# One pre-norm decoder layer on one core: the layer norm scaling of the next tile moves from VectorE to ScalarE in the cross and FFN passes

## The chip, the cores and the metric

The kernel runs on one core of a Trainium2 chip. The metric is the device time of one execution in microseconds (us). Engines are named as in the profile: PE is TensorE, PEld its weight loads, DVE is VectorE, ACT is ScalarE, POOL is GpSimd, SP is SyncE, which issues the DMAs.

## The reference

The input `x` has 16 sequences of 256 rows of 512 numbers. Three blocks follow one another, each with a layer norm without learned scale in front and a residual sum behind:

```
x = x + attention(layernorm(x))                 # RWKV-like time mixing, cumulative sums, 1024 inner channels
x = x + cross(layernorm(x), ctx, ctx, fside)    # one head: softmax((Q K^T + fside) / sqrt(32)) V, then Wo
x = x + ffn(layernorm(x))                       # sigmoid(xr Wr) * (relu(xk Wk)^2 Wv), xr and xk mix a row with the row before
layernorm(x) = (x - mean(x)) / sqrt(var(x) + 1e-5)
```

All of it is in float32.

## The kernel before

The kernel makes three passes over all rows, `attention_pass`, `cross_pass` and `ffn_pass`, each with its intermediate result in device memory. A pass goes over 8 tiles of two sequences, 512 rows; a tile is held in SBUF as 128 partitions by 4 pieces (`SUB`) by 512. Each engine has its own program, written out by hand, with a loop over the tiles (`over_tiles`: the first tile and the last ones stand outside the loop); engines wait for one another by semaphores that count. The order of the work on an engine is the order in its program, and a wait holds up whatever stands behind it on that engine.

Every matrix product is made in three parts, from a high part and a rest of both factors (`three`, lines 70 to 82), so that for each operand ScalarE makes the high part (`..._hi`, a copy with rounding) and VectorE or GpSimd the rest (`..._lo`, a subtraction). TensorE waits for the rest.

The layer norm of a tile is made ahead of its use. VectorE takes `bn_stats` and `bn_aggr` of the four pieces (`statistics`, `aggregate`), which give mean and variance in `mv`. GpSimd makes `rstd` from the variance (`rstd_of`: an addition and a power on 128x4). VectorE then scales the tile in place in `xin` (`normalise`: line 1333 in the cross pass, line 1732 in the FFN pass), four operations on 128x512, (x - mean) x rstd. TensorE transposes the scaled tile (`turn`: line 988 in the cross pass, line 1595 in the FFN pass), when the semaphore `normed` has counted all four.

*Cross pass.* While tile i is worked on, tile i+2 is scaled and turned. TensorE's program of a tile is: `scores` (4), `query` of tile i+1 (0, 1), `turn_probs`, `query` (2, 3), `context` 0 and 1, then for each of 4 chunks c: `output(c)`, `context(c+2)` while there is one, `turn(i+2, c)`. `output(c)` waits for `b_pc_lo` of chunk c, which VectorE makes (`pc_rest`) after ScalarE's copy (`pc_high`). On VectorE the scaling stands between `pc_rest(0)` and `pc_rest(1)`, the row products with `k_or_row` (`row_products`, line 1342) behind `pc_rest(1)`. On ScalarE the stretch is `q_high(2)`, `context_high(1)`, `context_high(2)`, `q_high(3)`, `context_high(3)`, `pc_high(0)`. GpSimd makes `rstd`, then the rests of the context, then adds the output bias. At the start of the pass tiles 0 and 1 are scaled outside the loop.

*FFN pass.* Tile i+1 is scaled and turned while tile i is worked on. TensorE: `receptance` (4), then `key(c)` and `turn(i+1, c)` for 4 chunks, then `value` (4). `key(1)` waits for `cap(3)` of the gate on VectorE (line 1752), which stands behind the scaling there. ScalarE makes the sigmoid's reciprocal of the gate from `exp`, `ln`, `exp` (`exp_r`, `first_reciprocal`); its first logarithm of a piece waits until GpSimd has added the residual of the tile before (`add`, line 1844), which stands behind `rstd_of` there.

The input of a later tile is loaded into the one buffer `xin` when all four turns of the tile before are done; loads and stores are issued by SyncE in the order of its own program.

Of the kernel before, what the change touches and what calls it, by code (L numbers as in the profile page):

```python
# [20 lines left out]
P = 128  # L21
# [33 lines left out]
def is_first(i):  # L55
    return isinstance(i, int) and i == 0
# [49 lines left out]
class Shared:  # L106
# [20 lines left out]
    def __init__(self, nc, ctx):  # L127
# [24 lines left out]
        self.stats, self.mv = sb("stats", [P, SUB, 6]), sb("mv", [P, SUB, 2])  # L152
        self.rstd, self.half, self.eps = sb("rstd", [P, SUB]), sb("half", [P, SUB]), sb("eps", [P, SUB])
        self.x1_stored, self.x2_stored = (ctx.enter_context(nc.semaphore(n)) for n in ("x1_stored", "x2_stored"))

# [689 lines left out]
def cross_pass(nc, sh, x1, ctx_in, ctx_t, fside, x2, ffn):  # L845
# [9 lines left out]
    with ExitStack() as ctx:  # L855
# [3 lines left out]
        def sem(name):  # L859
# [36 lines left out]
            sem(n) for n in ("veps_done", "rstd_done", "bo_added", "cxlo_done", "ctlo_done"))  # L896
        fwhi_done = sem("fwhi_done")

# [241 lines left out]
        def _(act):  # L1140
            sc = nc.scalar

            def x_high(i, k):
                wait(act, turned, i * KC + k + 1)
                sc.activation(xt_hi[:, k, :], turn_bank(i, k)[:, :], ACT.Copy).then_inc(xhi_done, 1)
# [58 lines left out]
            for n in range(KC):  # L1204
                fold_high(n)
            for k in range(KC):
                context_high(0, k)
# [4 lines left out]
            for c in range(KC):  # L1212
                q_high(0, c)
                context_high2(0, c)
            for k in range(KC):
                x_high(1, k)

            def body(i):
# [9 lines left out]
                if ahead:  # L1228
                    context_high(i + 1, 0)
                    q_high(i + 1, 2)  # L1230
                    context_high(i + 1, 1)
                    context_high(i + 1, 2)
                    q_high(i + 1, 3)
                    context_high(i + 1, 3)
                for c in range(KC):
# [23 lines left out]
        def _(dve):  # L1259
# [69 lines left out]

            def normalise(i):  # L1330
                wait(dve, rstd_done, i + 1)
                for s in range(SUB):
                    ve.tensor_scalar(xin[:, s, :], xin[:, s, :], mv[:, s, 0:1], rstd[:, s:s + 1],
                                     ALU.subtract, ALU.mult).then_inc(normed, 1)

            def row_products(i, subs=range(SUB)):
# [43 lines left out]
            for n in range(KC):  # L1380
                fold_rest(n)
            normalise(0)
            row_products(0)
# [12 lines left out]
            q_rest(0, 3)  # L1396
            normalise(1)
            row_products(1, (0, 1))

            def body(i):  # L1400
# [24 lines left out]
                for c in range(KC):  # L1425
                    pc_rest(i, c)
                    if c == 0 and ahead:
                        normalise(i + 2)
                    if c == 1 and two_ahead:
                        row_products(i + 2)  # L1430
                    if c >= 2 and two_ahead:
                        x_rest(i + 2, c - 2)
                    if not ahead and c:
                        if c == 1:
                            mix_ffn(0)
                        mix_ffn(c)
                        mixed_rest_ffn(c - 1)
# [13 lines left out]
        def _(pool):  # L1451
            gp = nc.gpsimd

            def rstd_of(i):
                wait(pool, mv_done, i * SUB + SUB)
                wait(pool, normed, i * SUB)
                gp.tensor_tensor(rstd[:, :], mv[:, :, 1], eps[:, :], ALU.add).then_inc(veps_done, 1)
                wait(pool, veps_done, i + 1)
                gp.tensor_tensor(rstd[:, :], rstd[:, :], half[:, :], ALU.pow).then_inc(rstd_done, 1)

# [54 lines left out]
def ffn_pass(nc, sh, x2, x3):  # L1515
# [4 lines left out]
    with ExitStack() as ctx:  # L1520
# [32 lines left out]
        st_done = sh.ffn_stats  # L1553
        mv_done, normed, veps_done, rstd_done = (sem(n) for n in ("mv_done", "normed", "veps_done", "rstd_done"))

# [100 lines left out]
        def _(act):  # L1656
            sc = nc.scalar

            def leave(i, k):
                wait(act, turned, i * KC + k + 1)  # L1660
# [36 lines left out]
            def body(i):  # L1697
                for s in range(SUB):
                    exp_r(i, s)
                    if s:  # L1700
                        first_reciprocal(i, s - 1)
                for c in range(KC):
                    relu_square(i, c)
# [12 lines left out]
        def _(dve):  # L1716
# [7 lines left out]
            def aggregate():  # L1724

                for s in range(SUB):
                    ve.bn_aggr(mv[:, s, :], stats[:, s, :]).then_inc(mv_done, 1)  # L1727

            def normalise(i):
                wait(dve, rstd_done, i)  # L1730
                for s in range(SUB):
                    ve.tensor_scalar(xin[:, s, :], xin[:, s, :], mv[:, s, 0:1], rstd[:, s:s + 1],  # L1732
                                     ALU.subtract, ALU.mult).then_inc(normed, 1)

# [47 lines left out]
            for k in range(KC):  # L1782
                mix("k", 0, k)
            normalise(1)

            def body(i):
                ahead = not is_last(i)
                for s in range(SUB):
                    if s >= 2 or not is_first(i):
                        cap(i, s)  # L1790
                    if s == 1 and ahead and not is_first(i):
                        aggregate()
                    if s == 2 and ahead and not is_first(i):
                        normalise(i + 1)
                    if s >= 2:
# [23 lines left out]
        def _(pool):  # L1819
            gp = nc.gpsimd  # L1820

            def rstd_of(i):
                wait(pool, mv_done, i * SUB)
                wait(pool, normed, (i - 1) * SUB)
                gp.tensor_tensor(rstd[:, :], mv[:, :, 1], eps[:, :], ALU.add).then_inc(veps_done, 1)
                wait(pool, veps_done, i)
                gp.tensor_tensor(rstd[:, :], rstd[:, :], half[:, :], ALU.pow).then_inc(rstd_done, 1)

# [108 lines left out]
```

## Time and profile before

| | before |
|---|---|
| three runs | 1625.69, 1631.31, 1631.98 us, median 1631.31 |
| profiled execution | span 1628.7 us from first to last instruction; what lies around the span is not listed |
| mean granted clock of TensorE | 0.950 of full speed |
| PE busy | 1418.3 us (87%) |
| PEld busy | 1137.8 us (70%) |
| DVE busy | 1399.1 us (86%) |
| ACT busy | 701.9 us (43%) |
| POOL busy | 819.5 us (50%) |
| chain of waits that ended last | reaches back to 1331.88 us: PE 14%, DVE 3% of the span |

Busy times are shares of the whole span. The cross pass takes about 994 to 1331 us, the FFN pass the rest. A tile of the cross pass takes 38.0 us inside the loop and a tile of the FFN pass 37.0 us. Matmuls overlap, and their ends are modelled, so the start of one against the start of the next tells more than their durations.

### The profile page before, as it was taken

To read this page: it belongs to the slowest core of one execution; us is meant where nothing else is said; L and a number is where in the kernel's file an instruction comes from. 1 tells how busy PE (TensorE), PEld (TensorE's weight loads), DVE (VectorE), ACT (ScalarE), POOL (GpSimd) and SP (SyncE) were. 2 spreads that over 40 slices of the span, in tenths; PEclk is the share of its full clock that TensorE was granted. 3 is DMA by queue.
4 is the path that set the end of the run, shared out by engine and by line. 5 is a ranking of instruction groups with operands and counts; after the bars stand their busy time and mean duration, and the time that the engine had idled before them with its cause. 6 is when DMAs were issued, how large, how long until landed. Compare 5 with 4: busy or idle time off the path is not lost. (4 is left out here: it accounts for less than half of the span.)

```text
span 1628.7 us, 19271 instructions
## 1 busy us (share of the span) xinstructions
PE 1418.3 (87%) x6330; PEld 1137.8 (70%) x6330; DVE 1399.1 (86%) x1886; ACT 701.9 (43%) x1269; POOL 819.5 (50%) x568
## 2 busy tenths in 40 slices
PE   6778888878878887977987978899999889999998
PEld 5556667656657766756766757788888767777776
DVE  7999999998999989989999998876677677788884
ACT  4443433444434443443434443333343535555553
POOL 4575456455455455545555465444444644445443
PEclk9989999999989989999989998999999999999999
DMA  5211100100100100100001304544444321222212
GB/s 165 61 52 53 52 0 26 52 0 26 52 0 26 52 13 13 52 26 26 26 1 52 136 1 143 194 142 142 142 158 165 116 90 42 90 102 78 102 52 78
DMA packets 54522, 113.75 MB, mean 70 GB/s; under 512 B 2768, under 2 KB 7120, under 8 KB 52560
## 3 DMA queue, kind: packets, MB, share of 16 engines
q1 hardware_dynamic: 54480, 113.22, 19.7%
q8 instruction: 22, 0.36, 0.1%
q14 instruction: 20, 0.16, 0.0%
HBM read 88.05 MB, written 25.17 MB: 70 GB/s over the span
## 5 line engine op out<-in xcount | busy, mean ns | idle before, releaser
L477 ACT ACTIVATE a_rc<-a_dd 128x512 f32<-128x512 f32 x64 | 40.4, 632 | 415.6 <-DVE a_dd L602 415.5
L783 POOL TENSOR_TENSOR a_euv<-a_eu,a_vv 128x512 f32<-128x512 f32 x64 | 110.6, 1728 | 207.3 <-DVE a_eu L577 159.9
L785 POOL TENSOR_TENSOR a_ss<-a_ss,a_eu 128x512 f32<-128x512 f32 x64 | 136.0, 2126 | 121.7 <-DVE a_ss L588 121.7
L374 PE MATMUL bank<-a_wo_hi,a_y_hi 128*128 128x512 f32 x256 | 111.6, 436 | 53.6 <-DVE xres L643 30.3
L793 POOL TENSOR_TENSOR a_dd<-a_dd,a_rc 128x512 f32<-128x512 f32 x64 | 84.6, 1322 | 119.7 <-ACT a_rc L479 119.6
L79 PE MATMUL bank<-a_xt_hi,a_wv_hi 128*128 128x512 f32 x224 | 93.6, 418 | 33.6 <-ACT a_uv L453 33.6
L374 PE MATMUL bank<-a_wo_lo,a_y_hi 128*128 128x512 f32 x256 | 108.9, 425 | 0.0
L374 PE MATMUL bank<-a_wo_hi,a_y_lo 128*128 128x512 f32 x256 | 108.3, 423 | 0.0
L374 PEld LDWEIGHTS bank<-a_wo_hi,a_y_hi 128*128 128x128 f32 x256 | 52.6, 206 | 73.6 <-issue 39.9
L79 PE MATMUL bank<-a_xt_hi,a_wk_hi 128*128 128x512 f32 x224 | 91.4, 408 | 12.0 <-DVE a_wk_lo L542 12.0
L602 DVE TENSOR_TENSOR a_dd<-a_rt,a_ss 128x512 f32<-128x512 f32 x64 | 94.6, 1478 | 2.3
L562 DVE SCALAR_TENSOR_TENSOR a_vv<-a_uv 128x512 f32<-128x512 f32 x64 | 65.6, 1024 | 32.1 <-ACT a_uv L453 31.6
L788 POOL TENSOR_TENSOR a_sv<-a_sv,a_euv 128x512 f32<-128x512 f32 x64 | 92.1, 1439 | 0.0
L81 PE MATMUL bank<-a_xt_hi,a_wv_lo 128*128 128x512 f32 x224 | 92.0, 411 | 0.0
L80 PE MATMUL bank<-a_xt_lo,a_wv_hi 128*128 128x512 f32 x224 | 91.6, 409 | 0.0
L617 DVE TENSOR_TENSOR a_y_lo<-a_yy,a_y_hi 128x512 fp32r<-128x512 f32 x64 | 89.9, 1404 | 0.7
L80 PE MATMUL bank<-a_xt_lo,a_wk_hi 128*128 128x512 f32 x224 | 90.1, 402 | 0.0
L1468 POOL TENSOR_TENSOR b_cx_lo<-b_cx,b_cx_hi 128x512 fp32r<-128x512 f32 x32 | 40.6, 1299 | 98.4 <-ACT b_cx_hi L1160 98.4
L81 PE MATMUL bank<-a_xt_hi,a_wk_lo 128*128 128x512 f32 x224 | 90.0, 402 | 0.0
L79 PE MATMUL bank<-a_xt_hi,a_wr_hi 128*128 128x512 f32 x224 | 87.6, 391 | 0.0
L81 PE MATMUL bank<-a_xt_hi,a_wr_lo 128*128 128x512 f32 x224 | 87.4, 390 | 0.0
L80 PE MATMUL bank<-a_xt_lo,a_wr_hi 128*128 128x512 f32 x224 | 87.2, 389 | 0.0
(245 smaller groups left out, 4716.8 us busy)
## 6 DMA issues: line engine op xcount, KB each, us to landing
xres<-in_x SPq DMA_DIRECT2D x8, 1024.0 KB, 5.3
x_after_attention<-xres SPq DMA_DIRECT2D x8, 1024.0 KB, 4.3
xin<-x_after_attention SPq DMA_DIRECT2D x8, 1024.0 KB, 5.6
b_ct<-in_ctx_t SPq DMA_DIRECT2D x8, 1024.0 KB, 4.9
b_cx<-in_ctx SPq DMA_DIRECT2D x8, 1024.0 KB, 7.9
xres<-x_after_attention SPq DMA_DIRECT2D x8, 1024.0 KB, 5.6
x_after_cross<-xres SPq DMA_DIRECT2D x8, 1024.0 KB, 4.3
xin<-x_after_cross SPq DMA_DIRECT2D x8, 1024.0 KB, 5.5
```

Of the source, the lines that this page charges most:

```text
L79: pe.matmul(out, ah, bh, start=(j == 0), stop=False)
L80: pe.matmul(out, ah, bl, start=False, stop=False)
L81: last = pe.matmul(out, al, bh, start=False, stop=(j == n - 1))
L374: last = te.matmul(acc[s][:, :], a[:, c % 2, t], b[:, c, :], start=(c == 0 and a is y_hi and b is wo_hi), stop=(c == HC - 1 and a is y_lo))
L562: ve.scalar_tensor_tensor(out=out[:, :, :], in0=u[m][:, :, 2:], scalar=(1.0 - MIX[m]) / MIX[m], in1=u[m][:, :, 0:T], op0=ALU.mult, op1=ALU ...
L602: ve.tensor_tensor(dd[:, :, :], rt[:, :, :], ss3[:, :, 0:T], ALU.mult).then_inc(d_done, 1)
L617: ve.tensor_tensor(y_lo[:, c % 2, :], flat(yy), y_hi[:, c % 2, :].bitcast(F32), ALU.subtract).then_inc(ylo_done, 1)
L783: gp.tensor_tensor(euv[:, :, :], eu[:, :, :], vv[:, :, :], ALU.mult).then_inc(euv_done, 1)
L785: gp.tensor_tensor(ss3[:, :, 0:T], ss3[:, :, 0:T], eu[:, :, :], ALU.add).then_inc(b_done, 1)
L788: gp.tensor_tensor(sv3[:, :, 0:T], sv3[:, :, 0:T], euv[:, :, :], ALU.add).then_inc(a_done, 1)
L793: gp.tensor_tensor(dd[:, :, :], dd[:, :, :], rc[:, :, :], ALU.mult).then_inc(rd_done, 1)
L1468: gp.tensor_tensor(cx_lo[:, s, :], cx[:, s, :], cx_hi[:, s, :].bitcast(F32), ALU.subtract).then_inc(cxlo_done, 1)
```

## The change

In the cross and the FFN pass the scaling of a tile is taken off VectorE's program and made by ScalarE: an Identity with `scale` rstd and `bias` -mean x rstd, both columns of 128 numbers, four operations on 128x512 as before, in place in `xin`. The bias is made by GpSimd in `rstd_of`, with two more operations on 128x4, a multiplication of the mean by -1 and one by `rstd`; `rstd_done` now counts the second. In the cross pass the scaling stands on ScalarE behind `q_high(3)` and ahead of `context_high(3)` and `pc_high(0)`; at the start of the pass it stands behind the first `fold_high` (tile 0) and behind the first `context_high2` (tile 1). In the FFN pass it stands behind `first_reciprocal(1)` and ahead of `exp_r(3)`; the scaling of tile 1 moves from the start of VectorE's program into ScalarE's first tile. The attention pass is unchanged.

```diff
--- before.py
+++ after.py
@@ -151,6 +151,7 @@
         self.mu_sb = sb("mu_sb", [P, 2, KC])
         self.stats, self.mv = sb("stats", [P, SUB, 6]), sb("mv", [P, SUB, 2])
         self.rstd, self.half, self.eps = sb("rstd", [P, SUB]), sb("half", [P, SUB]), sb("eps", [P, SUB])
+        self.nmr = sb("nmr", [P, SUB])
         self.x1_stored, self.x2_stored = (ctx.enter_context(nc.semaphore(n)) for n in ("x1_stored", "x2_stored"))
 
         self.bank = [ctx.enter_context(nc.psum_tensor(f"bank{j}", [P, N], F32)) for j in range(8)]
@@ -894,7 +895,7 @@
             sem(n) for n in ("st_done", "mv_done", "normed", "rq_made", "rq_moved"))
         veps_done, rstd_done, bo_added, cxlo_done, ctlo_done = (
             sem(n) for n in ("veps_done", "rstd_done", "bo_added", "cxlo_done", "ctlo_done"))
-        fwhi_done = sem("fwhi_done")
+        fwhi_done, nmean_done, rstd_made = sem("fwhi_done"), sem("nmean_done"), sem("rstd_made")
 
         def is_second(i):
             return isinstance(i, int) and i == 1
@@ -1140,6 +1141,12 @@
         def _(act):
             sc = nc.scalar
 
+            def normalise(i):
+                wait(act, rstd_done, i + 1)
+                for s in range(SUB):
+                    sc.activation(xin[:, s, :], xin[:, s, :], ACT.Identity, bias=sh.nmr[:, s:s + 1],
+                                  scale=rstd[:, s:s + 1]).then_inc(normed, 1)
+
             def x_high(i, k):
                 wait(act, turned, i * KC + k + 1)
                 sc.activation(xt_hi[:, k, :], turn_bank(i, k)[:, :], ACT.Copy).then_inc(xhi_done, 1)
@@ -1203,6 +1210,7 @@
 
             for n in range(KC):
                 fold_high(n)
+            normalise(0)
             for k in range(KC):
                 context_high(0, k)
             for k in range(KC):
@@ -1212,6 +1220,7 @@
             for c in range(KC):
                 q_high(0, c)
                 context_high2(0, c)
+            normalise(1)
             for k in range(KC):
                 x_high(1, k)
 
@@ -1231,6 +1240,7 @@
                     context_high(i + 1, 1)
                     context_high(i + 1, 2)
                     q_high(i + 1, 3)
+                    normalise(i + 2)
                     context_high(i + 1, 3)
                 for c in range(KC):
                     pc_high(i, c)
@@ -1327,12 +1337,6 @@
                 for s in range(SUB):
                     ve.bn_aggr(mv[:, s, :], stats[:, s, :]).then_inc(mv_done, 1)
 
-            def normalise(i):
-                wait(dve, rstd_done, i + 1)
-                for s in range(SUB):
-                    ve.tensor_scalar(xin[:, s, :], xin[:, s, :], mv[:, s, 0:1], rstd[:, s:s + 1],
-                                     ALU.subtract, ALU.mult).then_inc(normed, 1)
-
             def row_products(i, subs=range(SUB)):
 
                 for s in subs:
@@ -1379,7 +1383,6 @@
             aggregate()
             for n in range(KC):
                 fold_rest(n)
-            normalise(0)
             row_products(0)
             for k in range(KC):
                 x_rest(0, k)
@@ -1394,7 +1397,6 @@
             aggregate()
             q_rest(0, 2)
             q_rest(0, 3)
-            normalise(1)
             row_products(1, (0, 1))
 
             def body(i):
@@ -1424,8 +1426,6 @@
                     q_rest(i + 1, 3)
                 for c in range(KC):
                     pc_rest(i, c)
-                    if c == 0 and ahead:
-                        normalise(i + 2)
                     if c == 1 and two_ahead:
                         row_products(i + 2)
                     if c >= 2 and two_ahead:
@@ -1455,8 +1455,12 @@
                 wait(pool, mv_done, i * SUB + SUB)
                 wait(pool, normed, i * SUB)
                 gp.tensor_tensor(rstd[:, :], mv[:, :, 1], eps[:, :], ALU.add).then_inc(veps_done, 1)
+                gp.tensor_scalar(sh.nmr[:, :], mv[:, :, 0], -1.0, None, ALU.mult).then_inc(nmean_done, 1)
                 wait(pool, veps_done, i + 1)
-                gp.tensor_tensor(rstd[:, :], rstd[:, :], half[:, :], ALU.pow).then_inc(rstd_done, 1)
+                gp.tensor_tensor(rstd[:, :], rstd[:, :], half[:, :], ALU.pow).then_inc(rstd_made, 1)
+                wait(pool, nmean_done, i + 1)
+                wait(pool, rstd_made, i + 1)
+                gp.tensor_tensor(sh.nmr[:, :], sh.nmr[:, :], rstd[:, :], ALU.mult).then_inc(rstd_done, 1)
 
             def context_rest(i, k):
                 wait(pool, cthi_done, i * KC + k + 1)
@@ -1551,7 +1555,8 @@
         capped, rd_done, newton, gated, res_done, odd_res = (
             sem(n) for n in ("capped", "rd_done", "newton", "gated", "res_done", "odd_res"))
         st_done = sh.ffn_stats
-        mv_done, normed, veps_done, rstd_done = (sem(n) for n in ("mv_done", "normed", "veps_done", "rstd_done"))
+        mv_done, normed, veps_done, rstd_done, nmean_done, rstd_made = (
+            sem(n) for n in ("mv_done", "normed", "veps_done", "rstd_done", "nmean_done", "rstd_made"))
 
         TAIL = 2
         block = ctx.enter_context(nc.Block())
@@ -1656,6 +1661,12 @@
         def _(act):
             sc = nc.scalar
 
+            def normalise(i):
+                wait(act, rstd_done, i)
+                for s in range(SUB):
+                    sc.activation(xin[:, s, :], xin[:, s, :], ACT.Identity, bias=sh.nmr[:, s:s + 1],
+                                  scale=rstd[:, s:s + 1]).then_inc(normed, 1)
+
             def leave(i, k):
                 wait(act, turned, i * KC + k + 1)
                 for m in "rk":
@@ -1699,6 +1710,8 @@
                     exp_r(i, s)
                     if s:
                         first_reciprocal(i, s - 1)
+                    if s == 2 and not is_last(i):
+                        normalise(i + 1)
                 for c in range(KC):
                     relu_square(i, c)
                     if not is_last(i):
@@ -1726,12 +1739,6 @@
                 for s in range(SUB):
                     ve.bn_aggr(mv[:, s, :], stats[:, s, :]).then_inc(mv_done, 1)
 
-            def normalise(i):
-                wait(dve, rstd_done, i)
-                for s in range(SUB):
-                    ve.tensor_scalar(xin[:, s, :], xin[:, s, :], mv[:, s, 0:1], rstd[:, s:s + 1],
-                                     ALU.subtract, ALU.mult).then_inc(normed, 1)
-
             def mix(m, i, k):
 
                 wait(dve, diffed, i * KC + k + 1)
@@ -1781,7 +1788,6 @@
             aggregate()
             for k in range(KC):
                 mix("k", 0, k)
-            normalise(1)
 
             def body(i):
                 ahead = not is_last(i)
@@ -1790,8 +1796,6 @@
                         cap(i, s)
                     if s == 1 and ahead and not is_first(i):
                         aggregate()
-                    if s == 2 and ahead and not is_first(i):
-                        normalise(i + 1)
                     if s >= 2:
                         refine(i, s - 2)
                 for c in range(KC):
@@ -1823,8 +1827,12 @@
                 wait(pool, mv_done, i * SUB)
                 wait(pool, normed, (i - 1) * SUB)
                 gp.tensor_tensor(rstd[:, :], mv[:, :, 1], eps[:, :], ALU.add).then_inc(veps_done, 1)
+                gp.tensor_scalar(sh.nmr[:, :], mv[:, :, 0], -1.0, None, ALU.mult).then_inc(nmean_done, 1)
                 wait(pool, veps_done, i)
-                gp.tensor_tensor(rstd[:, :], rstd[:, :], half[:, :], ALU.pow).then_inc(rstd_done, 1)
+                gp.tensor_tensor(rstd[:, :], rstd[:, :], half[:, :], ALU.pow).then_inc(rstd_made, 1)
+                wait(pool, nmean_done, i)
+                wait(pool, rstd_made, i)
+                gp.tensor_tensor(sh.nmr[:, :], sh.nmr[:, :], rstd[:, :], ALU.mult).then_inc(rstd_done, 1)
 
             def difference(i, k):
                 wait(pool, xt_left, i * KC + k + 1)
```

## Rows read from the trace of the kernel before

**Rows 1.** Who waited for whom, cross pass: engine, line, releaser, total us, times, longest.

```profile
PE bank L988 <- DVE xin L1333: 6.7, 6, 1.2
PE bank L1089 <- DVE b_pc_lo L1263: 3.5, 2, 1.9
PE bank L79 <- DVE b_q_lo L1271: 3.2, 2, 2.7
PE bank L988 <- DVE b_xt_lo L1263: 2.6, 1, 2.6
```

**Rows 2.** Who waited for whom, FFN pass.

```profile
PE bank L79 <- DVE c_gate L1752: 12.4, 8, 4.0
PE bank L1595 <- DVE xin L1732: 1.1, 5, 0.2
```

**Rows 3.** Timeline of TensorE, cross tile: start us, duration us, work, [idle before <-releaser].

```profile
1162.36 0.39 PE L1089 MATMUL bank<-b_l_hi,b_pc_hi 128*128 128x512 f32 x1
1166.47 0.28 PE L81 MATMUL bank<-b_pt_hi,b_cx_lo 128*128 128x256 f32 x1
1167.94 0.63 PE L988 MATMUL bank<-ident_sb,xin 128*128 128x128 f32 x4 [1.20 <-DVE xin L1333]
```

**Rows 4.** Timeline of VectorE, same cross tile.

```profile
1161.35 0.69 DVE L1263 TENSOR_TENSOR b_pc_lo<-bank,b_pc_hi 128x512 fp32r<-128x512 f32 x1 [0.58 <-ACT b_pc_hi L1182]
1161.96 5.75 DVE L1333 TENSOR_SCALAR xin<-xin,mv,rstd 128x512 f32<-128x512 f32 x4
```

**Rows 5.** Timeline of ScalarE, same cross tile.

```profile
1159.29 0.69 ACT L1149 ACTIVATE b_q_hi<-bank,qb 128x512 fp32r<-128x512 f32 x1 [1.00 <-PE bank L81]
1159.88 0.62 ACT L1155 ACTIVATE b_ct_hi<-b_ct 128x512 fp32r<-128x512 f32 x1
1160.72 0.60 ACT L1182 ACTIVATE b_pc_hi<-bank 128x512 fp32r<-128x512 f32 x1 [0.22 <-PE bank L81]
```

**Rows 6.** Timeline of ScalarE: two operations with a bias tile in a row, four without.

```profile
902.29 0.71 ACT L463 ACTIVATE a_eu<-a_kt,a_buk 128x512 f32<-128x512 f32 x1
902.90 0.71 ACT L465 ACTIVATE a_ee<-a_ee,a_col 128x512 f32<-128x512 f32 x1
...
1142.28 2.18 ACT L1160 ACTIVATE b_cx_hi<-b_cx 128x512 fp32r<-128x512 f32 x4
```

**Rows 7.** Timeline of GpSimd, one FFN tile.

```profile
1448.97 0.20 POOL L1825 TENSOR_TENSOR rstd<-mv,eps 128x4 f32<-128x4 f32 x1 [2.87 <-DVE mv L1727]
1449.25 1.02 POOL L1827 TENSOR_TENSOR rstd<-rstd,half 128x4 f32<-128x4 f32 x1
1450.24 5.60 POOL L1844 TENSOR_TENSOR xres<-xres,c_grec 128x512 f32<-128x512 f32 x4
```

**Rows 8.** Timeline of ScalarE, same FFN tile.

```profile
1451.57 0.63 ACT L1678 ACTIVATE c_grec<-c_gate 128x512 f32<-128x512 f32 x1 [2.38 <-POOL xres L1844]
1453.94 0.63 ACT L1680 ACTIVATE c_grec<-c_grec 128x512 f32<-128x512 f32 x1
```

**Rows 9.** Timeline of TensorE, same FFN tile.

```profile
1456.26 0.65 PE L1595 MATMUL bank<-ident_sb,xin 128*128 128x128 f32 x4 [0.22 <-DVE xin L1732]
1458.11 0.50 PE L79 MATMUL bank<-c_mixed_k_hi,c_wk_hi 128*128 128x512 f32 x1 [1.20 <-DVE c_gate L1752]
```

**Rows 10.** Timeline of ScalarE and TensorE, start of the FFN pass.

```profile
1337.70 0.61 ACT L1678 ACTIVATE c_grec<-c_gate 128x512 f32<-128x512 f32 x1
...
1346.86 0.60 PE L1595 MATMUL bank<-ident_sb,xin 128*128 128x128 f32 x4
```

**Rows 11.** Timeline of VectorE, start of the cross pass.

```profile
999.05 2.90 DVE L1333 TENSOR_SCALAR xin<-xin,mv,rstd 128x512 f32<-128x512 f32 x4
1007.87 1.28 DVE L1263 TENSOR_TENSOR b_xt_lo<-bank,b_xt_hi 128x512 fp32r<-128x512 f32 x2
```

**Rows 12.** Busy time of each engine by stretch, then granted clock (PEclk), DMA share, GB/s.

```profile
1009.00:1012.00 3.00, 3.00 (x13) 2.72 (x12) 1.54 (x5) 1.92 (x4) 0.00 (x0) 0.58 0.08 21
1040.00:1043.00 3.00, 2.65 (x12) 2.17 (x12) 2.96 (x10) 0.63 (x1) 0.22 (x2) 1.00 1.03 431
```
## The prediction

> **What bounds the kernel now.** I read the page first: TensorE is busy 87% of the span and VectorE 86%, so the shares alone don't say which of them sets the pace. The view that decides is who waited for whom, one pass at a time. In the cross pass TensorE waits for VectorE's scaling (line 1333) six times, 6.7 us in all; once 1.6 us of the 3.5 us on `b_pc_lo` stand behind the same scaling; 2.6 us before a turn and 3.2 us on `b_q_lo` lie at the pass's start [rows 1]. In the FFN pass the gate cap (line 1752) holds TensorE 12.4 us and the scaling itself 1.1 us [rows 2]. So TensorE works through both passes without a pause on VectorE except for these 28 us, and 28 us is the most that relieving VectorE can bring, although 64 scalings leave it.
>
> The timelines of one tile show where the pause lies. Cross: `output(0)` starts at 1162.36; behind it `context(2)` issues its last matmul at 1166.47 and the next tile's `turn` could start 0.12 us later, but starts at 1167.94 [rows 3], because VectorE's four scalings run from 1161.96 for 5.75 us [rows 4]. That is 1.35 us in each of five tiles (the sixth of the six waits belongs to the pass's start); in tile 6, which has no turn, `output(1)` loses the 1.6 us. These are 8.35 us in all; the first tile I count at nothing. FFN: `turn` starts at 1456.26 and `key(1)` at 1458.11 although it should follow 0.35 us behind [rows 9]; `cap(3)` stands behind the scalings on VectorE. Without either pause `turn` would start at about 1455.9, which is the 0.22 us of idle time in its row and the load of its first weights.
>
> **The change, part by part.** *Removed:* 4 scalings a tile from VectorE. *Added to ScalarE:* 4 Identity operations, 128x512, SBUF to SBUF, with scale and bias from a column. No row has both. Four copies with neither take 2.18 us, 0.52 us from start to start; two operations with a bias column are 0.61 us apart [rows 6]. The first column costs 0.09 us, so I give the second as much: c = 0.70 us, bounds 0.61 (the second is free) and 0.80 (no overlap between neighbours: 0.71 alone, plus 0.09). The Trainium skill ("ScalarE: Activation LUTs", section "What ACT_TABLE_LOAD costs") says that each pointer operand adds about 93 ns and that neighbours overlap by about 93 ns: its figures make an estimate of 0.80 alone and 0.71 in a row, and with that the sum below would be 0.6 us higher. No run here shows an operation with two.
>
> *Cross tile.* `normalise` stands on ScalarE behind `q_high(3)` and ahead of `context_high(3)` and `pc_high(0)`. Now `q_high(3)` starts at 1159.29, the copy at 1159.88, `pc_high(0)` at 1160.72 [rows 5], and `b_pc_lo` from it is done at 1161.35 + 0.69 = 1162.04 [rows 4], in time for 1162.36. With the four in between, `pc_high(0)` starts at 1159.88 + 4c + 0.54 = 1163.22; the rest is 1.32 us later, 1164.54, and `output(0)` starts at about 1164.60 instead of 1162.36. So TensorE pauses 2.24 us in a new place, and the old 1.35 us go: the queue behind the waiting engine decides, not the engine's load. Seven tiles pay this: 7 x 2.24 - 8.35 = +7.3 us.
>
> *GpSimd.* One constant multiply and one product on 128x4 are added. The 128x4 add takes 0.20 us, the power 1.02, with 0.08 between [rows 7]; at the add's price, 0.51 us. Bounds: 0.1 and, if each costs what the power costs, 2.2 us. In the cross pass this is hidden: the statistics are out 4 us before ScalarE reaches `normalise`. In the FFN pass it is not, because the residual additions that free `c_grec` stand behind it: they start at 1450.24 + 0.51.
>
> *FFN tile.* The first logarithm follows that addition and starts at 1451.57 now [rows 8], so at about 1452.05 (the addition loses its rival on VectorE and gets some 0.05 shorter). From there to the point of `normalise` are 2.37 + 0.53 = 2.90 us of ScalarE's own work [rows 8]: 1454.95. Four scalings end at 1454.95 + 2.80 + 0.09 = 1457.84, `turn` starts at 1457.95, `key(1)` at 1458.30 against 1458.11 [rows 9]. `cap(3)` is no longer late, but the turn is: +0.2 us in six tiles, +1.2 us. On the same engine `exp(3)` and the last reciprocals stand behind it; they still come ahead of what `key(2)` needs.
>
> *Start of the FFN pass.* TensorE stands idle 4.0 us before `key(0)` [rows 2], for a cap that stands behind the first scalings, and `turn` begins at 1346.86. In the new order ScalarE's first logarithm is at 1337.70 [rows 10], so `normalise` runs from 1340.60 and the turn follows at 1343.6. GpSimd's rests for `key(0)` start 0.5 to 1.3 us later than now and allow about the same time. Gain 3.3 us.
>
> *Start of the cross pass.* Now VectorE scales from 999.05 for 2.90 us, then makes four row products beside GpSimd and reaches `b_xt_lo` only at 1007.87 [rows 11], for which the third turn waits 2.6 us [rows 1]; after that pause the granted clock was 0.58 from 1009 to 1012 [rows 12]. On ScalarE the scalings start at 999.05 + 0.5 at the latest and end by 1002.4. The row products run behind each piece on a VectorE that has nothing else to do, and the context copies, which start GpSimd's large subtractions, now come behind the scalings; so the products no longer meet GpSimd, end by 1004, and the first `b_xt_lo` is there by 1005.9, when the turn's place in TensorE's program comes. That gives the 2.6 us of the wait and, at 0.58 of the clock for 3 us, (1 - 0.58) x 3 = 1.3 us: 3.9 us. Tile 1's first turn keeps about half of its 0.8 us of the 6.7 [rows 1]: 0.4 us gained. The load of tile 2 is issued behind tile 1's row products, and these no longer follow the scalings on one engine; that is worth about 1.2 us more and shortens the 2.7 us on `b_q_lo` [rows 1]. Gain 5.5 us, uncertain by 2.
>
> *Sum:* +7.3 + 1.2 - 3.3 - 5.5 = -0.3 us on a span of 1628.7 us. That span lies 2.6 us under the median of the runs, 1631.31, within their 1625.69 to 1631.98; on the median it is 1631.0 us. With c = 0.61 the four terms are +4.8, -1.0, -3.7, -5.9: -5.8 us. With c = 0.80 they are +10.1, +3.6, -2.9, -5.1: +5.7 us. GpSimd at its upper price adds 6 x 1.7 = 10 us in the FFN tiles, at its lower takes 2 us; the row of the same shape is the nearer one. No DMA is issued in another place: the loads into `xin` still wait for the fourth turn.
>
> **The rivals.**
> *The clock falls (slower).* The pause moves from 1.35 to 2.24 us in the cross tile and from two short ones to one of 2.1 us in the FFN tile. A pause of 2.6 us was followed by a clock of 0.58; one of 2.7 us, the longest on `b_q_lo`, by 1.00 from 1040 on [rows 1, 12]. So it can fall, at some 1.3 us each time; if it falls in all 13 tiles, +17 us, 1648 us; in half of them 1639 us. It decides from about six tiles on. Against it: in both places TensorE has worked without pause for some 30 us before, as it had before the pause of 2.7 us.
> *The second column is free (a little faster).* [...]
> *VectorE sets the pace (much faster).* The 16 groups of scalings, up to 5.75 us each [rows 4], would come back, 92 us: 1539 us; but the pauses allow 28 us at most [rows 1, 2], so 1603 at best.
> *ScalarE's operations do not overlap:* +5.7 us, 1637.0 us.
>
> **How the numbers follow.** About 0.5%, 8 us, is what a measurement of this kernel tells from no change. Forecast as worked out 0.56, clock 0.16, free column 0.16, no overlap 0.07, VectorE 0.05. Range 1618 to 1642 us: c from 0.61 to 0.80 (1625.5 to 1637), 2 us for the starts, a clock that falls in half of the tiles or a dearer GpSimd above, 5 us between single runs below. Faster: the VectorE case, half of the free-column case, and 0.07 of the forecast, whose start terms may be larger, 0.20. Slower: the clock case and a little of no overlap, 0.18. The same: 0.62.
>
> **What would show it.** The Identity operations 0.70 us apart; `output(0)` of a cross tile 2.2 us behind the end of `context(1)`, waiting for `b_pc_lo`, and no wait at the cross `turn`; in the FFN tile `turn` at `key(0)`'s end plus 2.1 us, waiting for ScalarE, and no wait for `cap(3)`; cross tiles of 38.9 us instead of 38.0, FFN tiles of 37.2 instead of 37.0; the starts 5.5 and 3.3 us shorter. The forecast is wrong if `pc_high(0)` is not late, if the clock falls in the tiles, or if the starts keep their pauses.

## The result and the profile after

The changed kernel takes 1636.33 us (median of nine runs, 1630.51 to 1638.88) against 1631.31 (nine runs, 1625.69 to 1632.55): 1.0035 times as long, 95% interval 1.0021 to 1.0049. The forecast was 1631.0 and "the same within 0.5%". The time lies inside the range and inside that bound, but it is some 5 us slower, and the interval lies wholly above 1. The profiled execution has a span of 1633.0 us against 1628.7, and a mean granted clock of 0.945 against 0.950.

Who waited for whom in the changed kernel, cross pass (columns as in [rows 1]):

```profile
PE bank L1090 <- DVE b_pc_lo L1273: 17.7, 8, 3.3
PE bank L79 <- DVE b_q_lo L1281: 1.5, 2, 1.0
...
PE bank L989 <- ACT xin L1147: 0.6, 1, 0.6
```

And the FFN pass, against [rows 2]:

```profile
PE bank L1600 <- ACT xin L1667: 11.6, 6, 2.0
PE bank L79 <- POOL c_mixed_k_lo L1845: 1.5, 2, 0.7
PE bank L79 <- DVE c_gate L1759: 1.1, 1, 1.1
```

The 6.7 us of [rows 1] on the scaling have shrunk to 0.6, and the 12.4 us of [rows 2] on the cap to 1.1. In their place TensorE waits seven times before `output(0)` of a cross tile (2.05 to 2.07 us each, 14.4 of the 17.7 us), once before `output(2)` of the last cross tile (3.3 us), and six times before the FFN `turn` (11.6 us). The timeline of one cross tile shows how. TensorE, against [rows 3]:

```profile
1160.55 0.28 PE L81 MATMUL bank<-b_pt_hi,b_cx_lo 128*128 128x256 f32 x1
1162.88 0.50 PE L1090 MATMUL bank<-b_l_hi,b_pc_hi 128*128 128x512 f32 x1 [2.05 <-DVE b_pc_lo L1273]
...
1168.76 0.60 PE L989 MATMUL bank<-ident_sb,xin 128*128 128x128 f32 x4
```

ScalarE in the same tile, against [rows 5]:

```profile
1157.60 0.69 ACT L1156 ACTIVATE b_q_hi<-bank,qb 128x512 fp32r<-128x512 f32 x1 [0.99 <-PE bank L81]
1158.18 2.92 ACT L1147 ACTIVATE xin<-xin,nmr,rstd 128x512 f32<-128x512 f32 x4
1161.01 0.62 ACT L1162 ACTIVATE b_ct_hi<-b_ct 128x512 fp32r<-128x512 f32 x1
1161.53 1.06 ACT L1189 ACTIVATE b_pc_hi<-bank 128x512 fp32r<-128x512 f32 x2
```

VectorE, against [rows 4]:

```profile
1162.14 1.29 DVE L1273 TENSOR_TENSOR b_pc_lo<-bank,b_pc_hi 128x512 fp32r<-128x512 f32 x2 [3.06 <-ACT b_pc_hi L1189]
```

The four scalings run from 1158.18 to 1161.01 on ScalarE, the first `pc_high` follows at 1161.53, `b_pc_lo` at 1162.14, and `output(0)` starts 2.33 us behind the last matmul of `context(1)` instead of 0.12. The `turn` at 1168.76 waits for nothing. The same in an FFN tile, GpSimd against [rows 7]:

```profile
1451.66 0.20 POOL L1829 TENSOR_TENSOR rstd<-mv,eps 128x4 f32<-128x4 f32 x1 [3.21 <-DVE mv L1740]
1451.82 0.23 POOL L1830 TENSOR_SCALAR nmr<-mv 128x4 f32<-128x4 f32 x1
1452.01 1.04 POOL L1832 TENSOR_TENSOR rstd<-rstd,half 128x4 f32<-128x4 f32 x1
1453.20 0.20 POOL L1835 TENSOR_TENSOR nmr<-nmr,rstd 128x4 f32<-128x4 f32 x1
1453.40 5.49 POOL L1852 TENSOR_TENSOR xres<-xres,c_grec 128x512 f32<-128x512 f32 x4
```

ScalarE, against [rows 8]:

```profile
1454.72 0.63 ACT L1689 ACTIVATE c_grec<-c_gate 128x512 f32<-128x512 f32 x1 [2.84 <-POOL xres L1852]
...
1457.63 2.92 ACT L1667 ACTIVATE xin<-xin,nmr,rstd 128x512 f32<-128x512 f32 x4
```

TensorE, against [rows 9]:

```profile
1458.33 0.40 PE L81 MATMUL bank<-c_mixed_k_hi,c_wk_lo 128*128 128x512 f32 x1
1460.67 0.92 PE L1600 MATMUL bank<-ident_sb,xin 128*128 128x128 f32 x4 [1.95 <-ACT xin L1667]
1461.25 0.78 PE L79 MATMUL bank<-c_mixed_k_hi,c_wk_hi 128*128 128x512 f32 x1
```

The turn waits 1.95 us for ScalarE, and `key(1)` follows at once. But its first matmul is recorded with 0.78 us, where such a one otherwise has about 0.5: the engine runs at half speed here. That is the view the forecast gave too little weight. Stretches of 5 to 8 us of the changed kernel (columns as in [rows 12]; the granted clock is the third figure from the right), the first four behind the pause before `output(0)` of tiles 1 to 4, the fifth behind the pause before `output(2)` of the last tile, the others behind a pause before the FFN `turn`:

```profile
1085.00:1090.00 5.00, 5.00 (x22) 4.14 (x21) 4.61 (x7) 0.00 (x0) 5.00 (x4) 0.66 0.65 210
1123.00:1128.00 5.00, 3.60 (x19) 3.10 (x20) 4.22 (x6) 1.10 (x3) 4.79 (x4) 1.00 0.43 146
1163.00:1169.00 6.00, 6.00 (x27) 5.07 (x28) 5.61 (x8) 0.04 (x1) 6.00 (x4) 0.72 0.48 175
1202.00:1207.00 5.00, 4.05 (x22) 3.54 (x23) 4.53 (x7) 0.65 (x2) 5.00 (x4) 1.00 0.52 184
...
1320.00:1328.00 8.00, 5.68 (x14) 4.48 (x15) 7.43 (x12) 4.06 (x8) 0.00 (x0) 0.57 0.39 133
1385.00:1391.00 6.00, 5.91 (x23) 4.81 (x24) 2.24 (x5) 5.84 (x11) 1.04 (x1) 0.72 0.64 222
1423.00:1428.00 5.00, 4.35 (x23) 3.67 (x24) 2.00 (x4) 4.91 (x9) 0.31 (x1) 1.00 0.66 215
1460.00:1466.00 6.00, 5.33 (x21) 4.40 (x22) 2.25 (x5) 5.87 (x11) 1.04 (x1) 0.72 0.59 200
```

A clock of 0.66 over 5 us or 0.72 over 6 us is the same loss, (1 - 0.66) x 5 = 1.7 us of full clock; microsecond by microsecond the clock is at 0.5 in it, 1.2 GHz instead of 2.4, and at 1.00 around it. I call it a fall. Counted so over the cross and FFN passes, the kernel before has four falls, none in a steady tile (one that is neither the first nor the last of its pass). The changed kernel has eight: behind four of the seven pauses before `output(0)` (1044, 1085, 1164, 1242), behind two of the six before the FFN turn (1385, 1460), and two together at the end of the cross pass (1320 to 1328).

That is one execution. The mean granted clock is known of every run: 0.943 to 0.948 in the nine of the changed kernel, median 0.944; 0.947 to 0.955 in the 53 of the kernel before that were made beside the experiments, medians 0.949 and 0.950.

The starts of the two passes became shorter. ScalarE at the start of the cross pass, against VectorE's in [rows 11]:

```profile
997.56 2.94 ACT L1147 ACTIVATE xin<-xin,nmr,rstd 128x512 f32<-128x512 f32 x4 [2.78 <-POOL nmr L1463]
```

The scaling ends at 1000.5 instead of 1001.95 (1.15 us of that come from ahead of the pass), and TensorE no longer waits before the third turn. ScalarE at the start of the FFN pass, against [rows 10], and below it TensorE's first turn there:

```profile
1342.20 0.62 ACT L1689 ACTIVATE c_grec<-c_gate 128x512 f32<-128x512 f32 x1
...
1345.09 2.92 ACT L1667 ACTIVATE xin<-xin,nmr,rstd 128x512 f32<-128x512 f32 x4
```

```profile
1348.07 0.66 PE L1600 MATMUL bank<-ident_sb,xin 128*128 128x128 f32 x4
```

The turn stands 5.87 us behind the first logarithm; before it was 9.16. Cut at the same instructions, the spans compare so (us; the third column is an experiment below, the changed kernel with TensorE kept at work in the pauses):

| stretch | before | after | after, clock held |
|---|---|---|---|
| start of the span to `output(0)` of cross tile 0 | 1049.21 | 1043.97 | 1045.00 |
| six cross tiles, to `output(0)` of tile 6 | 227.17 | 237.82 | 231.35 |
| to the turn of FFN tile 1 | 70.48 | 66.28 | 65.48 |
| six FFN tiles | 220.24 | 225.07 | 222.01 |
| to the end | 61.60 | 59.86 | 59.86 |
| span | 1628.70 | 1633.00 | 1623.70 |

The loss is all in the two rows of steady tiles, +10.7 and +4.8 us. The starts and the end gave 11.2 back. Holding the clock takes 6.5 us out of the cross tiles and 3.1 out of the FFN tiles. The last two rows are best read together: before, the pause of an FFN tile stands behind the turn at which the rows are cut, after the change ahead of it, so the sixth pause has passed from the last row to the one above. Together they are 281.84 us before, 284.93 after and 281.87 with the clock held: what the FFN tiles lost is the two falls.

### The profile page after: what moved, and what is told of

It is laid out like the page before. It is cut to its first block and busy times, and to the rows that moved or that the text cites. A ratio compares the mean times of both kernels' runs of the same rounds, so it can differ in the third digit from the quotient of the medians.

```text
span 1633.0 us, 19321 instructions
## 1 busy us (share of the span) xinstructions
PE 1420.7 (87%) x6330; PEld 1141.0 (70%) x6330; DVE 1352.8 (83%) x1822; ACT 744.2 (46%) x1333; POOL 827.4 (51%) x600
## 5 line engine op out<-in xcount | busy, mean ns | idle before, releaser
L478 ACT ACTIVATE a_rc<-a_dd 128x512 f32<-128x512 f32 x64 | 40.4, 632 | 414.6 <-DVE a_dd L603 414.5
L794 POOL TENSOR_TENSOR a_dd<-a_dd,a_rc 128x512 f32<-128x512 f32 x64 | 84.5, 1320 | 119.8 <-ACT a_rc L480 119.7
L596 DVE TENSOR_SCALAR a_rt<-a_rt 128x512 f32<-128x512 f32 x64 | 84.8, 1325 | 0.0
```

The costliest lines, as they stand in the source:

```text
L596: ve.tensor_scalar(rt[:, :, :], rt[:, :, :], SIG_CAP, 1.0, ALU.min, ALU.add).then_inc(t_done, 1)
L794: gp.tensor_tensor(dd[:, :, :], dd[:, :, :], rc[:, :, :], ALU.mult).then_inc(rd_done, 1)
```

## The experiments

Two theories. Theory 1: the work is as the sum had it, and the difference is the clock's falls behind the new pauses. Theory 2: the queue and the late scaling cost more than the sum allows, whatever the clock. Times below are medians against runs of the kernel before on the same chip: 1628.56 us for one pass at a time, the clock held and the scaling moved in both passes, 1629.86 for the other four kernels. Read ratios across the two groups, not microseconds.

**One pass at a time.** The first kernel keeps the change in the cross pass and takes the FFN pass from before; the second does the reverse.

```diff
 # cross pass alone: ffn_pass as before
...
-                    if s == 2 and not is_last(i):
-                        normalise(i + 1)        # on ScalarE
...
+                    if s == 2 and ahead and not is_first(i):
+                        normalise(i + 1)        # on VectorE
```

> ScalarE scales in the cross pass alone; the FFN pass is that of before. Read from the two traces, the stretch up to the last cross tile is 4.5 us longer after the change (1337.13 against 1332.63 us at the third receptance group), with seven falls of the granted clock in it against three. Theory 1 (clock): the pauses alone cost the cross pass next to nothing (start -6.3 us, seven tiles about +1 us each, the end of the pass up to +1), and each further fall of the granted clock adds 1.7 us; expected 1634 to 1638 us, with falls behind about half of the seven pauses before output(0), and tile periods in two groups, near 38.6 us without a fall and near 40.2 with one. Theory 2 (queue: the place on ScalarE is what costs, whatever the clock): the same total, but tile periods that do not fall into two groups by the clock. Rival 3 (the loss is the FFN pass's): 1626 us or less, since the cross pass on its own gains its shorter start.

Measured: 1635.76 us, 1.0034 times before (1.0020 to 1.0047). The pass alone carries the whole loss. From `output(0)` to `output(0)` its tiles take 40.33, 38.79, 40.10, 38.77, 40.37 and 40.11 us. The stretches behind the pauses of its tiles 0 to 3:

```profile
1047.00:1053.00 6.00, 6.00 (x29) 5.23 (x28) 5.61 (x7) 0.56 (x2) 5.79 (x4) 0.72 0.52 182
1087.00:1093.00 6.00, 6.00 (x35) 5.23 (x34) 5.61 (x8) 1.09 (x2) 6.00 (x4) 1.00 0.48 175
1126.00:1132.00 6.00, 6.00 (x28) 5.08 (x28) 5.61 (x8) 0.43 (x1) 5.89 (x4) 0.72 0.48 175
1166.00:1172.00 6.00, 6.00 (x36) 5.24 (x35) 5.61 (x8) 1.09 (x2) 6.00 (x4) 1.00 0.53 175
```

The pause is 2.06 or 2.07 us in all of them, and VectorE's work is the same 5.61 us. Where the clock is 0.72 TensorE issues 28 or 29 matmuls in 6 us, where it is 1.00 it issues 35 or 36. The two groups of periods are the two levels of the clock, as theory 1 said; the tiles' work does not differ.

> ScalarE scales in the FFN pass alone; the cross pass is that of before. From the third receptance group to the end the change took 0.2 us less in its trace: start -3.3 us, two falls of the clock +3.4, the tiles about 0. Theory 1 (clock): 1629 to 1633 us, within 0.3% of before; FFN tile periods 37.0 us where the clock holds through the turn and 38.6 where it falls to half behind it. Theory 2 (queue): 1632 to 1634, since every FFN tile would carry +0.2 to 0.5 us. Rival 3 (the loss is the FFN pass's): 1635 or more.

Measured: 1628.05 us, 0.9988 (0.9977 to 0.9998). This is a little better than theory 1's 1629 to 1633 and far from the rival's 1635. FFN tiles take 37.05, 38.55, 37.03, 38.60, 37.02 and 36.86 us, again two groups. The start of the pass, some 3 us shorter, pays for the two falls.

**Holding the clock.** TensorE gets unneeded matmuls in its pauses (what they write is overwritten), so that it is idle for some 0.2 us instead of 2.1. In the last cross tile 13 of them stand before `output(0)`, ahead of the pause before `output(2)`.

```diff
             def output(i, c):
-                wait(pe, pclo_done, i * KC + c + 1)
                 if c == 0:
                     wait(pe, res_done, i * SUB)
...
+                    for _ in range(13 if is_last(i) else 8):
+                        te.matmul(acc[0][:, :], cut(l_hi, 0, 0), l_hi[:, 0, :], start=True, stop=True)
+                wait(pe, pclo_done, i * KC + c + 1)
...
+                        if c == 0:                      # FFN, before turn(i + 1, 0)
+                            wait(pe, gated, i * SUB)
+                            for _ in range(8):
+                                te.matmul(acc[0][:, :], cut(w_hi["v"], 0, 0), w_hi["v"][:, 0, :],
+                                          start=True, stop=True)
```

> The changed kernel, with unneeded 128x512 matmuls on TensorE in its pauses: 8 before output(0) of each cross tile (13 in the last), 8 before turn(i+1, 0) of each FFN tile, into the accumulators that the next group starts afresh. Eight take about 1.9 us, so a pause of 2.1 us shrinks to some 0.2, and what waits behind it is at most 0.1 us later. Theory 1 (clock): the falls of the granted clock behind the pauses go (six of 1.7 us in the tiles, perhaps two at the end of the cross pass), so the time falls by 8 to 13 us from 1636 to 1623 to 1628, below before; the work still goes at its old pace, with cross tiles of 38.5 to 38.8 us and FFN tiles of 37.0 in all. Theory 2 (queue): the scaling comes as late as ever and the clock only accompanies it: 1635 to 1638, no change from the changed kernel.

Measured: 1626.34 us, 0.9986 (0.9976 to 0.9996): from 0.35% above the kernel before to 0.14% below it, 8 us at that ratio. Timeline of TensorE in a cross tile of this kernel:

```profile
1158.57 2.02 PE L1088 MATMUL bank<-b_l_hi 128*128 128x512 f32 x8
1160.81 0.51 PE L1092 MATMUL bank<-b_l_hi,b_pc_hi 128*128 128x512 f32 x1 [0.22 <-DVE b_pc_lo L1275]
```

Its stretches behind the places of the pauses:

```profile
1043.00:1049.00 6.00, 5.79 (x30) 4.63 (x29) 4.48 (x7) 1.70 (x4) 5.18 (x4) 1.00 0.82 292
1163.00:1169.00 6.00, 6.00 (x38) 5.37 (x37) 5.74 (x8) 1.09 (x2) 4.28 (x3) 1.00 0.35 146
...
1320.00:1328.00 8.00, 8.00 (x36) 6.35 (x34) 7.17 (x12) 0.63 (x1) 0.00 (x0) 1.00 0.37 141
1378.00:1384.00 6.00, 5.86 (x30) 4.55 (x30) 2.22 (x5) 5.87 (x11) 1.04 (x1) 1.00 0.69 208
```

`output(0)` still waits for the late `b_pc_lo`: from the end of `context(1)` to it the time is as long as after the change. Only the clock is different, 1.00 in all of these stretches and without a fall in either pass; the mean granted clock of its twelve runs is higher too, median 0.952. Cross tiles take 38.5 to 38.8 us, FFN tiles 37.0, all alike. The scaling is as late as it was, and the time goes: theory 2 falls.

**The same for the kernel before.** It has four falls too, so unneeded matmuls were put at those places.

```diff
+            unneeded(8, bank[0], m_hi)      # ahead of turn(0, 2)
...
+                if is_last(i):                  # ahead of turn_probs(i, 1), of context(i, 0): 5 each
+                    unneeded(5, acc[0], l_hi)   # ahead of output(i, 0): 8
...
+                if is_first(i):                 # FFN, ahead of key(0, 0): 16
```

> The kernel before, with unneeded 128x512 matmuls in the four places where its clock fell in the trace: 8 before the third turn at the start of the cross pass, 5 and 5 and 8 in the last cross tile (before its second turn of probabilities, its first context product and output(0)), 16 before key(0, 0) in the FFN pass. Theory 1: four falls of 1.7 us go, so 1628.6 to 1631.3 less 6.8 us, 1621 to 1625; against the changed kernel with its clock held (1626.3) this is the change's work alone, by the two traces about 2 us in the change's favour, by the prediction's sum 0.3, so 1626 to 1628 for this one if nothing but clock and work is in it. Theory 2: no change, 1628 to 1631.

Measured: 1627.52 us, 0.9988 (0.9978 to 0.9999). That misses the 1621 to 1625 of four full falls. The trace keeps one fall, a new one at 1040. The three that went in the last cross tile and at the FFN start shorten that stretch by 2.9 us (67.54 against 70.48), not by 5.1; that the slow matmuls stood beside other engines' work there is a guess that no run tests. With the clock held in both kernels, but for this one fall, the change is worth 0.9986 / 0.9988 = 0.9998, that is -0.3 us, uncertain by about 0.15% or 2.4 us. This agrees with the forecast's own sum of work, -0.3; it does not prove it to the microsecond.

**Moving the scaling.** If the pauses are the trouble, ScalarE should scale when nobody waits for it: in the cross pass two pieces each behind `pc_high(0)` and `pc_high(1)`, in the FFN pass in the gap ahead of the first logarithm.

```diff
                     q_high(i + 1, 3)
-                    normalise(i + 2)
                     context_high(i + 1, 3)
                 for c in range(KC):
                     pc_high(i, c)
+                    if ahead and c < 2:
+                        normalise(i + 2, (2 * c, 2 * c + 1))
...
                     exp_r(i, s)
+                    if s == 1 and not is_last(i):
+                        normalise(i + 1)
                     if s:
                         first_reciprocal(i, s - 1)
-                    if s == 2 and not is_last(i):
-                        normalise(i + 1)
```

> The changed kernel with the scaling put elsewhere in ScalarE's own order: in the cross pass all four context_high first, then pc_high(0), two pieces, pc_high(1), two pieces; in the FFN pass right after exp_r(1), ahead of first_reciprocal(0), in a gap of 2.8 us where ScalarE waited for res_done. The pieces are as many and as long. Both theories expect the pauses of 2.1 us to go. Theory 1: with the pauses their clock falls go too: -7 x 2.1 - 6 x 2.0 - about 8 x 1.7, less what comes in their place (about 4 us): 1598 to 1612. Theory 2 (the pauses cost, the clock does not): -7 x 2.1 - 6 x 2.0 at most: 1610 to 1618. Rival 3 (VectorE or GpSimd sets the pace as soon as the pause is gone): 1622 or more.

Measured: 1603.95 us, 0.9841 (0.9827 to 0.9856), 26 us under before at that ratio. ScalarE in a cross tile of this version:

```profile
1148.78 0.62 ACT L1162 ACTIVATE b_ct_hi<-b_ct 128x512 fp32r<-128x512 f32 x1
1149.62 0.60 ACT L1189 ACTIVATE b_pc_hi<-bank 128x512 fp32r<-128x512 f32 x1 [0.22 <-PE bank L81]
1150.12 1.51 ACT L1147 ACTIVATE xin<-xin,nmr,rstd 128x512 f32<-128x512 f32 x2
1151.53 0.58 ACT L1189 ACTIVATE b_pc_hi<-bank 128x512 fp32r<-128x512 f32 x1
1152.01 1.51 ACT L1147 ACTIVATE xin<-xin,nmr,rstd 128x512 f32<-128x512 f32 x2
```

The last piece ends at 1153.5; TensorE reaches the turn at 1155.50 and waits for nothing. Cross tiles take 36.21 us, the same in all, against 38.0 before. Who waited for whom in its FFN pass:

```profile
PE bank L79 <- DVE c_gate L1760: 9.0, 8, 1.2
PE bank L79 <- POOL c_mixed_k_lo L1846: 0.6, 2, 0.3
```

There the expected 2.0 us a tile shrink to 0.7 (36.33 against 37.0): the wait for the scaling is gone, and the cap, now behind VectorE's `refine`, takes 1.2 us of it.

The same move in the cross pass alone, with the FFN pass of the changed kernel:

> Of the version that moved the scaling in both passes, the cross pass's part alone; the FFN pass is that of the changed kernel. In the trace with both moved the cross tiles took 36.2 us (38.5 in the changed kernel with the clock held, 40.1 where it fell). If the clock's falls are part of what the move saves: 1636.3 less 7 x 2.3 for the tiles and less five to six falls of 1.7, 1609 to 1614. If only the pauses count (theory 2): 1618 to 1621. The rest of the gain, 6 to 9 us, is the FFN pass's.

Measured: 1614.35 us, 0.9907 (0.9892 to 0.9923): just above the 1609 to 1614 that count the falls, and under the 1618 of the pauses alone.

And in the FFN pass alone, with the cross pass of the changed kernel:

> The FFN pass's part of the move alone; the cross pass is that of the changed kernel. In the trace with both moved the FFN tiles took 36.3 us against 37.0 with the pause before the turn, because VectorE's cap takes the pause's place (1.2 us a tile); so 6 x 0.7 and the two falls of 1.7 behind the turns go: 1636.3 - 4.2 - 3.4 = 1629, 1627 to 1631. If the pause were all of it (2.0 a tile): 1624 or less.

Measured: 1628.42 us, 0.9996 (0.9986 to 1.0006), as expected. Its trace has falls behind four of the seven pauses before `output(0)` once more. Against the changed kernel's 1.0035 the two parts are worth 1.28% and 0.39%, together 1.67%; both at once are worth 1.94%, so the difference of 0.27%, 4 us, is at the edge of what these intervals tell.

**The pause alone.** The version with the scaling moved in both passes, with four unneeded Identity pieces at the old place on ScalarE. Now the useful scaling is early, and only what stands behind the pieces is late.

```diff
                     q_high(i + 1, 3)
...
+                    for s in range(SUB):
+                        sc.activation(spare[:, s, :], ct[:, 3, :], ACT.Identity, bias=qb[:, 0:1],
+                                      scale=qb[:, 1:2]).then_inc(spare_done, 1)
                     context_high(i + 1, 3)
```

> The version with the scaling moved in both passes (1604.0 us), and at the old place in the cross pass, ahead of the last context_high, four unneeded Identity pieces of the same shape with a bias and a scale column, into a spare tile that nobody reads. So the useful scaling is early and only the pause before output(0) is back, some 2.2 us in seven tiles. Theory 1: 7 x 2.2 and three to four falls of the clock of 1.7 us, the end of the pass included: 1604 + 15 + 6 = 1623 to 1628, with tiles of 38.4 and 40.1 us. Pauses without clock: 1618 to 1621. Theory 2 (what costs is that the scaled tile is late): 1604 to 1607.

Measured: 1629.02 us, 1.0001 (0.9991 to 1.0010), 1.60% or 26 us above the version without them. Its cross pass waits:

```profile
PE bank L1092 <- DVE b_pc_lo L1280: 14.4, 7, 2.1
```

Seven pauses of 2.06 us are back, 14.4 us in all, and with them falls behind three of the seven and two at the pass's end; its steady tiles take 38.5 to 38.8 us without a fall and 40.1 to 40.4 with one. The time is 1 us above the expected 1628, and the profiled execution was the fastest of twelve (1624.89 to 1632.62), with the highest clock, 0.948; the others have 0.944 to 0.947, so they probably hold a fall or more besides. The pause's place in ScalarE's order is the cause, not the scaling's own lateness.

## Why the prediction was wrong

Its steps on the work held. Four Identity operations with two pointer columns take 2.92 us, and less the last one's 0.80 that is 0.706 apart (forecast 0.70). The estimate from the figures of the Trainium skill ("ScalarE: Activation LUTs", section "What ACT_TABLE_LOAD costs") was 0.80 alone and 0.71 in a row. The trace agrees with it, with 0.80 and 0.706. `output(0)` of the cross tile is 2.21 us late (2.24). GpSimd's additions start 0.47 us later behind its `rstd` chain (1453.40 - 1451.66 = 1.74 against 1.27 in [rows 7]; forecast 0.51). The FFN turn waits 1.95 us and `key(1)` no longer; tiles without a fall take 37.03 us (37.2). The FFN start, from the third receptance group to the turn, is 10.94 us instead of 14.23, the 3.3 forecast. The cross start gained 6.3 us (5.5): 5.24 in the table, of which 1.15 came from ahead of the pass, and the pause of 2.2 us that is already in it. And cross tiles without a fall take 38.5 to 38.8 us (38.9).

The step that failed is the first rival, "the clock falls", put at 0.16, and with it the sum's silent term of zero for falls in the steady tiles. The forecast argued that TensorE had worked without pause for 30 us before each new pause, as it had before a pause of 2.7 us behind which the clock stayed at 1.00. That was one counterexample taken for a rule, against a fall behind the only other pause for which it gives a clock, of 2.6 us. The trace of before has more, which the forecast doesn't mention. Its stretches behind two pauses of 1.41 us in a row, behind one of 1.88 and behind one of 4.05 us, and the row of the 1.88:

```profile
1301.00:1306.00 5.00, 3.87 (x21) 3.87 (x22) 1.18 (x3) 0.95 (x2) 5.00 (x5) 0.66 0.58 204
1318.00:1323.00 5.00, 4.35 (x12) 3.45 (x13) 4.93 (x8) 2.16 (x5) 0.00 (x0) 0.66 0.59 212
1342.00:1347.00 5.00, 4.59 (x14) 3.58 (x15) 3.58 (x6) 3.56 (x6) 0.00 (x0) 0.66 0.00 0
```

```profile
1318.65 0.75 PE L1089 MATMUL bank<-b_l_hi,b_pc_hi 128*128 128x512 f32 x1 [1.88 <-DVE b_pc_lo L1263]
```

The 3.5 us of [rows 1] on `b_pc_lo` are the 1.6 us that the forecast names and this 1.88, which it passed over. So a pause of 1.88 us was already followed by a fall in [rows 1]'s own pass, while the 1.2 us of the steady tiles were not, and the new pauses, of 2.06 us, are longer. Of the six pauses over 1.4 us in the two passes, the pair counted once, four were followed by a fall and two, of 2.7 and 1.6 us, were not. By these rows the rival's "half of the tiles, 1639 us" was no small chance, and it is near what came, 1636. Its price was too small as well: 1.3 us a fall, read from three slow microseconds of [rows 12] that begin behind the fall's start, where the tables above give (237.82 - 231.35) / 4 = 1.6 in a cross tile and (225.07 - 222.01) / 2 = 1.5 in an FFN tile. Six falls in the tiles are 9.5 us.

A smaller term is not the change's, as far as the runs tell. In the last cross tile the pause before `output(2)` is 3.30 us instead of 1.88, with the clock at 0.57 behind it. `b_pc_lo` stands there behind a VectorE subtraction that runs beside GpSimd's additions; it takes as long as before, 5.45 us against 5.46, but starts 3.92 us behind `output(0)` instead of 2.57. The kernel with the FFN pass alone, whose cross pass is that of before, has 3.30 us and the two falls as well; the one with the FFN scaling moved, whose cross pass is the changed one, has 1.84 us. Why it starts at different times stays open. The whole stretch still got 4.2 us shorter through the FFN start.

What stays open here: why, of pauses equal to 0.02 us, about half are followed by a fall (four of seven cross tiles after the change, with the cross pass alone and with the FFN scaling moved, three of seven with the pause put back) and of the FFN turns two of six. No experiment here was made to tell.

## What to carry to other kernels

Before an operation is moved to a less busy engine, list what stands behind its new place in that engine's order and who waits for it: the same four pieces cost 0.35% at one place of ScalarE's queue in each pass and gained 1.6% a few instructions away from it. Where TensorE gets a new pause, price it as the pause and a possible fall of the clock, and look through the whole trace of before for pauses of that length and the granted clock behind each, not for one example. Where a pause can't be removed, unneeded matmuls in it kept the clock up here, worth 0.5% in the changed kernel but only 0.1% in the kernel before.

## What the runs showed of the hardware

- No fall follows the 1.2 us pauses of the steady tiles before. In the cross tiles of four kernels a fall follows 15 of 28 pauses of 2.05 to 2.07 us, and in three kernels 6 of 18 pauses of 1.8 to 2.0 us before the FFN turn. A fall is a granted clock of 0.5, 1.2 GHz, and costs 1.7 us of full clock; the two together at the end of the cross pass cost twice this.
- The matmuls' records show a fall too: 0.63 to 0.79 us for 128x512 at half clock, about 0.4 to 0.5 at full.
- The unchanged attention pass loses 1.7 us of full clock 42 to 45 times in about 990 us in these traces; one more or one less may be a good part of the scatter between runs of one kernel, which no run here tests.
- A VectorE subtraction of 128x512 took 5.45 us beside four additions on GpSimd (5.03 us) and 0.68 us right after them.
